# Fused attention layer: value products moved behind both transposes of a unit, and TensorE's mask unit moved by one

### What is the reference?

```python
# x: (4, 1024, 512), 16 heads of 32, attention_bias (4, 16, 1024, 1024), src_mask (4, 1, 1024, 1024)
x = _L0_cond_ref(x, ...)                 # low-rank conditioning, gated by a safety score
x = _ln(x) * (1.0 + scale) + shift
q, k, v = ...                            # (4, 16, 1024, 32) each
scores = jnp.einsum('bhqd,bhkd->bhqk', q / math.sqrt(HEAD_DIM), k)
scores = scores + attention_bias
scores = jnp.where(src_mask, -jnp.inf, scores.astype(jnp.float32))
probs = jax.nn.softmax(scores, axis=-1).astype(v.dtype)
ctx = jnp.einsum('bhqk,bhkd->bhqd', probs, v)
x = x + (ctx @ Wo + bo)
h = _ln(x) * g2 + beta2
return x + _gelu2(h @ W1 + b1) @ W2 + b2
```

### What does the change do?

The visits of value products go from the odd units to the even ones, and in a unit they stand behind both halves' transposes, so that the next unit's scores follow them at once. The unit whose mask TensorE adds is r = 4 and no longer r = 3.

```diff
-PE_MASKS = (3,)
+PE_MASKS = (4,)
...
-        VALUES_AT = ((), (0, 1), (), (2, 3), (), (4, 5), (), (6, 7))
+        VALUES_AT = ((0, 1), (), (2, 3), (), (4, 5), (), (6, 7), ())
...
                     of = None if first and h == 0 else (g, h - 1) if h else (g - 1, HG - 1)
                     transposes(g, j, 0)
+                    transposes(g, j, 1)
                     for kc in VALUES_AT[r] if of else ():
                         values(*of, kc)
-                    transposes(g, j, 1)
                     if of and r == NQT - 1:
                         reciprocals(*of)
```

### Where does the old version spend its time?

The page is one execution under the profiler, slowest core; times in us unless marked ns, Lnnn a source line. Parts: engine busy times, 40 slices in busy tenths (PEclk is TensorE's granted clock), DMA queues, the critical chain, the costliest instruction groups (busy, mean ns, idle before and its releaser), DMA issues. The chain is left out here.

```text
span 2363.9 us, 45390 instructions
## 1 busy us (share of the span) xinstructions
PE 2251.6 (95%) x14661; PEld 1693.0 (72%) x14725; DVE 1612.3 (68%) x2869; ACT 1245.6 (53%) x2194; POOL 1175.0 (50%) x707
## 2 busy tenths in 40 slices
PE   7499999789999999999999999789999999999999
PEld 1377777557777777777777777567888888888887
DVE  6467667279999999999999999555444444444443
ACT  2134344378888989988888898432121212112121
POOL 4333333299998999899989998110101010010100
PEclk9799999899999999999999999999999999999999
DMA  6389989899999999999999999332211111111110
GB/s 240 104 289 329 324 298 330 321 406 349 347 351 373 347 347 342 378 343 349 338 368 368 341 343 328 91 117 72 67 63 49 49 40 58 39 59 62 40 36 18
DMA packets 242688, 538.37 MB, mean 228 GB/s; under 512 B 29741, under 2 KB 82989, under 8 KB 242618
## 3 DMA queue, kind: packets, MB, share of 16 engines
q1 hardware_dynamic: 231256, 519.83, 60.8%
q10 hardware_dynamic: 11362, 17.67, 2.2%
HBM read 419.94 MB, written 117.47 MB: 227 GB/s over the span
## 5 line engine op out<-in xcount | busy, mean ns | idle before, releaser
L1006 POOL TENSOR_TENSOR b_bias<-b_bias,b_mask 128x1024 f32<-128x1024 f32 x448 | 946.3, 2154 | 110.4 <-DMA b_mask<-mask_scratch 66.8
L1166 DVE CUSTOM_DVE_ANT_0 b_bias<-b_p_s,b_bias 128x1024 f32<-128x1024 f32 x512 | 619.9, 1211 | 30.1 <-POOL b_bias L1006 18.4
L1104 ACT ACTIVATE b_prob<-b_bias,b_negmax 128x1024 f32<-128x1024 f32 x512 | 588.6, 1150 | 91.6 <-DVE b_negmax L1166 81.4
L1043 PEld LDWEIGHTS b_p_t<-k_ident,b_prob 128*128 128x128 f32 x4096 | 474.6, 141 | 180.7 <-issue 106.1
L1043 PE MATMUL b_p_t<-k_ident,b_prob 128*128 128x128 f32 x4096 | 587.3, 276 | 1.7 <-ACT b_probt L1113 1.6
L1550 ACT ACTIVATE f_act_f<-f_p_h,f_b 128x512 f32<-128x512 f32 x128 | 88.0, 688 | 627.9 <-PE f_p_h L1460 625.0
L1175 DVE COPY b_probt<-b_p_t 128x512 f32<-128x512 f32 x512 | 352.5, 689 | 63.8 <-PE b_p_t L1043 63.0
L1024 PE MATMUL b_p_s<-b_key,b_q 128*128 128x512 f32 x1024 | 365.5, 438 | 21.3 <-DMA b_q<-q_scratch 14.5
L1385 POOL TENSOR_TENSOR f_ht_f<-f_y,f_b 128x512 f32<-128x512 f32 x32 | 41.1, 1284 | 683.1 <-DVE f_y L1578 639.3
L1113 ACT ACTIVATE b_probt<-b_p_t 128x512 f32<-128x512 f32 x512 | 297.4, 581 | 7.6 <-PE b_p_t L1043 7.6
L1057 PE MATMUL b_p_pair<-b_probt,b_val 128*32 128x256 f32 x4096 | 274.3, 386 | 1.1 <-DVE b_ctxn L1190 1.1
(11 more groups left out here) (207 smaller groups left out, 2731.3 us busy)
## 6 DMA issues: line engine op xcount, KB each, us to landing
b_bias<-in_fside_Bx16xSxS SPq DMA_DIRECT2D x512, 512.0 KB, 5.9
b_key<-k_scratch SPq DMA_DIRECT2D x64, 512.0 KB, 6.1
b_q<-q_scratch SPq DMA_DIRECT2D x64, 512.0 KB, 7.0
q_scratch<-a_out_hi SPq DMA_DIRECT2D x64, 256.0 KB, 2.4
q_scratch<-a_out_lo SPq DMA_DIRECT2D x64, 256.0 KB, 2.4
k_scratch<-a_out_hi SPq DMA_DIRECT2D x64, 256.0 KB, 3.8
k_scratch<-a_out_lo SPq DMA_DIRECT2D x64, 256.0 KB, 3.8
c_xin<-in_x SPq DMA_DIRECT2D x4, 2048.0 KB, 13.2
```

The source lines that it names most:

```text
L1006: pool.tensor_tensor(bias[:, buf, :], bias[:, buf, :], mask[:, r, :], ALU.add).then_inc(masked, 1)
L1043: last = pe.transpose(bank[:, c * P:(c + 1) * P], prob[:, j % NPROB, kc * P:(kc + 1) * P], keep["ident"][:, :])
L1104: act.activation(prob[:, j % NPROB, :], bias[:, j % NBIAS, :], ACT.Exp, bias=negmax[:, h % 2, col:col + 1], scale=-1.0, accum_out=total[:, ...
L1166: dve.tensor_tensor_reduce(bias[:, j % NBIAS, :], p_s[j % 2][:, :], bias[:, j % NBIAS, :], -1.0, NO_KEY, ALU.add, ALU.min, negmax[:, h % 2 ...
```

### How fast was the old version?

| what | before |
|---|---|
| median of three runs | 2366.19 us |
| profiled execution, its own time | 2365.71 us |
| its span | 2363.9 us |
| TensorE busy over the span | 2251.6 us (95%) |
| TensorE busy in 900 to 1000 us (attention) | 99.59 us |
| VectorE, ScalarE, GpSimd busy in the same stretch | 93.04, 89.70, 87.75 us |
| granted clock there | 1.00 |

### What did the forecast say?

The prediction took TensorE, busy 99.6% of the stretch, to set the pace: 2366 - 20 (cheaper visit exits) + 10 (one wait per head) = 2356 us, range 2338 to 2373 us, with chances 0.6 faster, 0.2 within 0.2%, 0.2 slower.

### Did it help?

The kernel now needs 0.82% more time.

The kernel became slower: 2387.4 us (median of four runs, 2384.72 to 2388.11) against 2366.25 us for the kernel before in the same comparison, a ratio of 1.0082 with a 95% interval of 1.0069 to 1.0094. The forecast was 2356 us.

A forecast was written before the change was run, and what follows sets the result against it.

The forecast's parts named there:

- TensorE sets the pace, and only switches and waits count: In attention, TensorE is busy 99.6% and VectorE 93%; instruction order counts only through switches of kind and new waits.
- Scores behind a visit, in place of transposes, save about 0.08 us per visit: At each visit's exit on TensorE, the step from transposes to scores falls away: 63 heads x 4 visits, 20 us saved.
- The first visit of a head will wait 0.1 to 0.2 us, say 0.16, for VectorE's last copy and normalization: In unit 0, TensorE arrives after about 2.95 us, VectorE finishes after 3.03; with restart, 63 x 0.16 = 10 us lost.
- banks keep room: Other waits in attention, for PSUM banks and score banks, were claimed to keep room; no cost was added.
- The mask's shift is neutral: Moving the mask unit costs nothing, as its products stay in a unit without a visit.
- The strongest way to slower, 2379 us: Exit into scores costs as much as into transposes, score weights not loading under the visit; 0.2 us wait per head.

### Why was the prediction wrong?

The main cause of the measured outcome: the new order takes a cheap step away from TensorE, which sets the pace, the one from transposes straight to scores; and with the mask moved nothing hides the time in which VectorE finishes a head before the first visit. The first costs about 11 us (252 visits x 0.043 us), the second about 10 us (63 heads x 0.16 us); 2366 + 21 = 2387 us was measured. With the mask unit alone put back into the changed kernel, it took 2376.01 us, so that the two halves are seen apart.

- *TensorE sets the pace, and only switches and waits count.* Right: in attention it is 99.6% busy before and 99.8% after at the full clock, and the loss per head (15.98 to about 16.31 us) is found whole in its steps from start to start.
- *Scores behind a visit, in place of transposes, save about 0.08 us per visit.* This is the step that failed, in sign: 20 us were to be saved, and about 11 us were lost. The forecast took the step from transposes to scores for a cost that falls away. It is a gain: before the change, eight transposes in front of scores take 0.79 us from start to start. In front of a visit eight take 0.97 and four 0.53, so four more take 0.44 and eight 0.88; scores therefore start 0.09 us earlier than the transposes' own rate would let them. The new order has this early start once per pair of units and not twice. Leaving the visit did become cheaper, 0.02 us (scores behind a visit 0.57 us, elsewhere 0.55) in place of 0.06 us (four transposes behind a visit 0.41 us, and 0.79 - 0.44 = 0.35 without one). Net: -0.04 + 0.09 = 0.05 us more per visit by these rounded steps, 0.043 by the steps over all heads. With the visit directly behind the scores and ahead of all eight transposes, which keeps both early starts, a pair takes 3.83 us as before and the kernel 2369.32 us (ratio 1.0004 to the kernel before, 0.9994 to 1.0013). With the visits only put behind both transposes, in the odd units and with the mask in its old place, the kernel took 2382.96 us (ratio 1.0070, 1.0047 to 1.0093): about 8 us for the order, as the last visit of each head is there not followed by scores and loses nothing, and 7 us for a wait on a PSUM bank at a group's end, which the changed kernel does not have there.
- *The first visit of a head will wait 0.1 to 0.2 us, say 0.16, for VectorE's last copy and normalization.* The size is right (0.09 to 0.26 us, 0.16 on average), and VectorE's end of the head is the cause, as the run with the mask put back shows; but the sum behind it was lucky. VectorE took 3.03 us from the scores of unit 7 to the end of the normalization, as forecast. TensorE would have been at the visit after 3.09 us (2.12 us to the start of the last transposes, and 0.97) and not after 2.95, so VectorE was not the later one: the 0.09 us of the plain heads come from the 0.15 us between the normalization's end and the visit's start. The longest wait, at a group's start, is for a PSUM bank that the same last copy has to empty, where the forecast had said that banks keep room.
- *The mask's shift is neutral.* Wrong in this order. At r = 3 the mask products, 0.45 us, lie in unit 0 ahead of the transposes and the first visit, and hide the wait whole: with them back there the normalization ends 0.51 us before the visit, which starts 0.96 us behind its transposes as all others do; at r = 4 they lie in unit 1, behind that visit. Putting the mask back saved 11.4 us of the changed kernel's time. In the order of before the same shift costs nothing (2366.03 us with it alone). The forecast priced the wait for the new place and did not ask what the old place would have hidden.
- *The strongest way to slower, 2379 us: the exit saves nothing and each head waits 0.2 us.* It had the right side, but it let the saving only go to zero, where it became a cost; so even this path stopped 8 us short.

What stays open: that scores start early behind transposes is read from the starts (0.03 us behind the last transpose's start, where transposes follow each other at 0.11 us), and why they can is not shown. In the trace the weight load for scores starts 0.03 us ahead of the scores while transposes still run, and the weight load of a visit behind transposes starts with the visit, after 0.17 us in which the loader idles. The Trainium skill, in "TensorEngine Tiling (Array Packing)", section "Key Properties", says that a change of tiling mode drains TensorE. The visits, with 32 weight columns beside 128 for everything else, are such a change, and the idle loader agrees with it; but each visit has two such changes in every order tried here, so the rule alone would not tell the orders apart.

### What carries over to other kernels?

Where one engine runs without gaps, price an order by all its steps from start to start, those that fall away too: a pair of kinds that overlaps well is worth keeping, and a block put between them loses the overlap even if its own exit gets cheaper. When work is moved towards its producer, look for what lay between them and hid the latency; here 0.45 us of mask products in the right unit decided half of the loss. Read buffer rotations at their seam, too: where three PSUM banks rotate and one is taken again two transposed halves later at a group's end, in place of three, the order with nothing between those halves waited 0.46 us.

### What did the runs show of the hardware?

I had not expected that the price of a visit depends on the pair of kinds that it separates. Beyond its own 1.00 us, that is in the steps beside it less the same steps where no visit stands, it costs 0.15 us between the two halves of the transposes (0.53 + 0.41 - 0.79), 0.15 us between scores and transposes (0.64 - 0.55 + 0.85 - 0.79), and 0.20 us between transposes and scores (0.97 - 0.79 + 0.57 - 0.55). A wait of 0.16 us per head on an engine that shows itself 99.8% busy is not visible in its busy share at all; only the distances from start to start show it.
